# Token rows for the attention values loaded by DMA from a token-wise input, instead of transposed on TensorE

### Which function is being tuned?

```python
x = x + conv(ln_c(x))            # ln_c: normalised over the channels
t = tokens(x)                    # (B, 2304, 256)
t = t + ffn(ln_t(t))
# conv: q, k, v = 1x1 projections of ln_c(x)
energy_H = einsum('bchw,bcjw->bhwj', q, k)   # along the column
energy_W = einsum('bchw,bchj->bhwj', q, k)   # along the row
att = softmax(concatenate([energy_H, energy_W], -1), -1)
out = gamma * (einsum('bcjw,bhwj->bchw', v, att_H) + einsum('bchj,bhwj->bchw', v, att_W))
# ffn: sel = sigmoid(t @ expert_sel.T), top 2 of 32; relu(t @ keys[e]) @ values[e], weighted, added
```

### What does the change do?

The input comes in a second, token-wise layout, `x_tok` (batch, row, column, channel), made on the host. SyncE loads the column tiles of an image straight into six XT tiles (four in the place of xc); it also takes `rstd` through DRAM into RL, one factor per token in both orders. VectorE scales the column tiles before the gate. After a chunk of direction 0 is stored, ScalarE requests the row tile of that chunk into the same XT tile, and scales it four chunks later. `turn`, `keep` and xc go away, twelve more products are issued at the turn of directions, and `rank` stands ahead of the sums.

```diff
+    rows_d = x_tok.rearrange("b (n l a) w c -> b n (a w) l c", l=PAIRS, a=2)
+    cols_d = x_tok.rearrange("b h (n l a) c -> b n l a h c", l=PAIRS, a=2)
+    rstd_d = nc.dram_tensor("rstd_row", (NT,), F32, kind="Internal").ap()
# SyncE
+            def load_columns(i, n):
+                for a in range(2):
+                    d = cols_d[bass.ds(i, 1), n, :, a].rearrange("o l h c -> (o h) l c")
+                    sp.dma_start(XT[n][a * H:(a + 1) * H], d).then_inc(xt_loaded[n], 16)
             def front(i, p, both):
+                if both:
+                    sp.wait_ge(z_part[1], i * NJ)
+                    sp.sem_inc(sp_passed, 1)
+                for n in range(NCH):
+                    load_columns(i, n)
+                sp.wait_ge(rstd_ready, i + 1)
+                sp.sem_inc(sp_passed, 1)
+                sp.dma_start(rstd_d.rearrange("(t p) -> p t", p=P), sv[0][:, 3, :], allow_slow_non_contiguous=True).then_inc(rstd_out, 16)
+                sp.wait_ge(rstd_out, i * 16 + 16)
+                sp.sem_inc(sp_passed, 1)
+                sp.dma_start(RL[:, 1], rstd_d.rearrange("(r p) -> p r", p=L), allow_slow_non_contiguous=True).then_inc(rstd_in, 16)
+                by_w = rstd_d.rearrange("(h r a) -> a h r", h=H, a=2)
+                for a in range(2):
+                    sp.dma_start(RL[a * H:(a + 1) * H, 0], by_w[a], allow_slow_non_contiguous=True).then_inc(rstd_in, 16)
                 if not (isinstance(i, int) and i == B - 1):
                     ...
# GpSimd
                 pool.wait_ge(var_ready, i + 1)
+                if both:
+                    pool.wait_ge(rstd_out, i * 16)
# TensorE (turn and its calls go)
                     if o == 1:
+                        keep_warm(bank[4], 12)
                         pe.wait_ge(z_col, i * NJ + NJ)
-                        turn(1, 0)
+                        if both:
+                            pe.wait_ge(rank_used, i)
                     for n in range(NCH):
-                        if n + 1 < NCH and (o, n) != (0, 0):
-                            turn(o, n + 1)
                         attend(o, n)
# ScalarE (keep and the copies into xc go)
+                def scale_rows(n):
+                    if n == 0:
+                        act.wait_ge(rstd_in, i * 48 + 48)
+                    act.wait_ge(xt_loaded[n], i * 48 + 48)
+                    for l in range(PAIRS):
+                        last = nc.scalar.activation(XT[n][:, l], XT[n][:, l], ACT.Copy, scale=RL[:, 1, n * PAIRS + l:n * PAIRS + l + 1])
+                    last.then_inc(xt_ready[1], 1)
                 def store_z(n):
                     ...
+                    d = rows_d[bass.ds(i, 1), n].rearrange("o p l c -> (o p) l c")
+                    act.dma_start(XT[n], d).then_inc(xt_loaded[n], 16)
+                for n in range(NCH):
+                    store_z(n)
+                    if n >= LAG:                                  # LAG = 4
+                        scale_rows(n - LAG)
+                for n in range(NCH - LAG, NCH):
+                    scale_rows(n)
# VectorE, between the maxima and choose_top
+                dve.wait_ge(rstd_in, i * 48 + 48)
+                for n in range(NCH):
+                    dve.wait_ge(xt_loaded[n], i * 48 + 32)
+                    tt(XT[n], XT[n], RL[:, 0, n * PAIRS:(n + 1) * PAIRS].rearrange("p (l o) -> p l o", o=1).broadcast_to([L, PAIRS, C]),
+                       ALU.mult).then_inc(xt_ready[0], 1)
```

More of the change, by code:

```diff
@@ L17, with build @@
 PAGE = P
-def build(nc, x, Wq, bq, Wk, bk, Wv, bv, gamma, expert_sel, keys, values, out):
+def build(nc, x, x_tok, Wq, bq, Wk, bk, Wv, bv, gamma, expert_sel, keys, values, out):
     B, C, H, W = x.shape
@@ L78, in build @@
         owner_all = ctx.enter_context(nc.sbuf_tensor("owner_all", [P, NPAGE], F32))
-        X0, xn, xc = (three_at[:, k * XN:(k + 1) * XN].rearrange("p (c t) -> p c t", c=CH) for k in range(3))
+        X0, xn = (three_at[:, k * XN:(k + 1) * XN].rearrange("p (c t) -> p c t", c=CH) for k in range(2))
         X = [X0, sb("X1", [P, CH, NT])[:]]
@@ L85, in build @@
         PT = [sb(f"PT{o}", [L, H // 2, L]) for o in range(2)]
-        XT = sb("XT", [L, 2, PAIRS, C])
+        last_two = sb("last_two", [L, 2, PAIRS, C])
+        first_four = three_at[0:L, 2 * XN:2 * XN + 4 * PAIRS * C].rearrange("p (n l c) -> p n l c", n=4, c=C)
+        XT = [first_four[:, n] for n in range(4)] + [last_two[:, n] for n in range(2)]
+        RL = sb("RL", [L, 2, H // 2])
         R = sb("R", [P, NT])
@@ L172, in build @@
         normed = sem("normed")
-        xc_ready = sem("xc_ready")
         qk_done = sem("qk_done")
@@ L194, in build @@
         rsum_in = sem("rsum_in")
-        xt_turned = [sem(f"xt_turned{o}") for o in range(2)]
+        xt_loaded = [sem(f"xt_loaded{n}") for n in range(NCH)]
+        rstd_out = sem("rstd_out")
+        rstd_in = sem("rstd_in")
         xt_ready = [sem(f"xt_ready{o}") for o in range(2)]
@@ L244, in build @@
         THIRD = TPB // 3
+        LAG = 4
         SENT = 16 * THIRD * TOPK
@@ L579, in front @@
                     last.then_inc(shifted, 1)
[L581 to L594, removed]
                 def attend(o, n):
-                    pe.wait_ge(xt_ready[o], i * NJ + 2 * n + 2)
+                    pe.wait_ge(xt_ready[o], i * NCH + n + 1)
                     for c in range(CH):
@@ L603, in attend @@
                         for l in range(PAIRS):
-                            last = nc.tensor.matmul(bank[k % 4][:, l * L:(l + 1) * L], XT[:, n % 2, l, c * P:(c + 1) * P],
+                            last = nc.tensor.matmul(bank[k % 4][:, l * L:(l + 1) * L], XT[n][:, l, c * P:(c + 1) * P],
                                                     PT[o][:, n * PAIRS + l, :], start=True, stop=True)
                         last.then_inc(z_part[o], 1)
-                pe.wait_ge(xc_ready, i + 1)
-                turn(0, 0)
                 if both:
                     rank(i - 1)
-                turn(0, 1)
-                if both:
-                    pe.wait_ge(rank_used, i)
                 for o in range(2):
@@ L618, in front @@
                     for l in range(H):
-                        last = nc.tensor.matmul(bank[6][0:H, (1 + o) * P:(1 + o) * P + W], pick[:, H - 1 - l:2 * H - 1 - l],
+                        last = nc.tensor.matmul(bank[5][0:H, (1 + o) * P:(1 + o) * P + W], pick[:, H - 1 - l:2 * H - 1 - l],
                                                 PT[o][:, l // 2, (l % 2) * W:(l % 2 + 1) * W], start=(l == 0), stop=(l == H - 1))
@@ L632, in front @@
                             pe.wait_ge(sums_kept, i + 1)
-                            nc.tensor.transpose(bank[6][:, 0:P], SC[:], ident[:]).then_inc(sums_turned, 1)
+                            nc.tensor.transpose(bank[5][:, 0:P], SC[:], ident[:]).then_inc(sums_turned, 1)
             def back(i, p):
@@ L689, in front @@
                         sigmoid(i - 1)
[L691 to L694, removed]
                 for k in range(NJ):
@@ L719, in store_z @@
                                        bank[k % 4][:, 0:CT].rearrange("p (w h) -> p w h", h=H)).then_inc(z_col, 1)
-                keep(0, 0)
-                keep(0, 1)
+                    d = rows_d[bass.ds(i, 1), n].rearrange("o p l c -> (o p) l c")
+                    act.dma_start(XT[n], d).then_inc(xt_loaded[n], 16)
                 act.wait_ge(sums_ready, i * 2 + 2)
@@ L725, in front @@
                     act.wait_ge(rsum_out, i * 16)
[L726 to L735, removed]
+                nc.scalar.copy(SC[0:W, 0:H], bank[5][0:W, P:P + H])
+                nc.scalar.copy(SR[:], bank[5][0:H, 2 * P:2 * P + W]).then_inc(sums_kept, 1)
+                for n in range(NCH):
[4 more added lines that the diff above has]
+                    scale_rows(n)
             def back(i, p):
@@ L979, in front @@
                 dve.wait_ge(sums_turned, i + 1)
-                tt(SR[:], SR[:], bank[6][0:H, 0:W], ALU.add).then_inc(sums_added, 1)
+                tt(SR[:], SR[:], bank[5][0:H, 0:W], ALU.add).then_inc(sums_added, 1)
                 dve.wait_ge(sums_added, i + 1)
@@ L1323 @@
     b, c, h, w = arrays["in_x"].shape
+    tok = np.ascontiguousarray(arrays["in_x"].transpose(0, 2, 3, 1))
+    arrays["in_x_tok"] = tok
+    args.insert(1, nc.dram_tensor("in_x_tok", tok.shape, mybir.dt.from_np(tok.dtype), kind="ExternalInput").ap())
     out = nc.dram_tensor("out_dram", (b, h * w, c), F32, kind="ExternalOutput").ap()
```

### Where does the old version spend its time?

One profiled execution on the slowest core, in us unless ns is written; L12 is line 12 of the kernel. 1 busy time (PEld: TensorE's weight loads), 2 busy tenths in 40 slices (PEclk: granted clock), 3 DMA queues, 4 the chain that ended last, 5 costly groups with the idle time before them and its releaser, 6 DMA issues. The chain is left out here.

```text
span 1580.4 us, 28857 instructions
## 1 busy us (share of the span) xinstructions
PE 1322.9 (84%) x10004; PEld 1111.7 (70%) x10005; DVE 877.0 (55%) x2584; ACT 641.4 (41%) x1299; POOL 685.0 (43%) x674
## 2 busy tenths in 40 slices
PE   3879899989989989989989989780399789898880
PEld 3468688678768759759768768660399778787880
DVE  4504864864774764773774775553155455555452
ACT  0533443445345265155255254210255455454440
POOL 6010107207306305503602611706377777777773
PEclk9779989979989979989989988985699899999995
DMA  4996103103203012112212201612576899999976
GB/s 170 423 383 282 61 11 135 71 3 129 84 3 121 35 63 99 55 63 82 72 62 70 85 1 47 187 28 88 186 226 225 332 333 336 345 357 374 348 297 256
DMA packets 67268, 257.92 MB, mean 163 GB/s; under 512 B 15296, under 2 KB 19744, under 8 KB 61728
## 3 DMA queue, kind: packets, MB, share of 16 engines
q1 hardware_dynamic: 28464, 114.04, 21.2%
q0 software_dynamic: 31776, 123.45, 20.2%
q10 hardware_dynamic: 6912, 18.88, 3.0%
HBM read 113.51 MB, written 142.66 MB: 162 GB/s over the span
## 5 line engine op out<-in xcount | busy, mean ns | idle before, releaser
L359 POOL DMA_INDIRECT slots_dram<-x2t,slot x288 | 285.1, 990 | 536.6 <-DVE slot L885 451.3
L1141 POOL DMA_INDIRECT y_dram<-ybuf,y_to x320 | 322.5, 1008 | 117.8 <-issue 61.6
L1177 PE MATMUL bank<-three_at,hT 128*128 x640 | 172.0, 393 | 44.1 <-DVE ybuf L1274 44.0
L1274 DVE SCALAR_TENSOR_TENSOR ybuf<-bank,weight,pages_in 128x256 f32<-128x256 f32 x320 | 144.5, 480 | 77.7 <-PE bank L1177 77.6
L604 PE MATMUL bank<-PT,XT 96*128 96x96 f32 x1536 | 183.3, 274 | 0.0
L1167 PEld LDWEIGHTS bank<-xT,key 128*128 128x128 f32 x1280 | 172.1, 196 | 8.9 <-ACT xT L1206 0.2
L604 PEld LDWEIGHTS bank<-PT,XT 96*128 96x128 f32 x1536 | 177.8, 192 | 0.4
L1167 PE MATMUL bank<-xT,key 128*128 128x128 f32 x1280 | 172.7, 279 | 0.0
L1177 PEld LDWEIGHTS bank<-three_at,hT 128*128 128x128 f32 x640 | 110.8, 195 | 60.8 <-issue 50.6
L514 PE MATMUL bank<-below,ones_b 128*128 128x512 bf16 x400 | 130.2, 457 | 14.4 <-DVE QK L936 14.4
L433 PE MATMUL bank<-Z,wvT 128*128 128x384 f32 x384 | 134.7, 500 | 8.4 <-DVE X L795 6.9
(11 more groups left out here) (178 smaller groups left out, 2125.7 us busy)
## 6 DMA issues: line engine op xcount, KB each, us to landing
slots_dram<-x2t POOLq DMA_DIRECT2D x18, 2340.0 KB, 30.0
pages_in<-slots_dram SPq DMA_DIRECT2D x80, 520.0 KB, 5.5
y_in<-y_dram SPq DMA_DIRECT2D x48, 768.0 KB, 8.4
out_dram<-o_out ACTq DMA_DIRECT2D x48, 384.0 KB, 6.3
three_at<-in_x SPq DMA_DIRECT2D x4, 2304.0 KB, 8.5
X<-in_x SPq DMA_DIRECT2D x4, 2304.0 KB, 8.4
R<-rsum_row SPq DMA_DIRECT2D x8, 1152.0 KB, 7.5
y_dram<-ybuf,y_to POOLq DMA_INDIRECT x320, 5.3
```

Of the source, the lines that this page charges most:

```text
L359: nc.gpsimd.indirect_dma_start(out=slots_d, out_offset=bass.IndirectOffsetOnAxis(ap=slot[:, t, k:k + 1], axis=0), in_=x2t[:, t, :], in_off ...
L1141: nc.gpsimd.indirect_dma_start(out=y_d, out_offset=bass.IndirectOffsetOnAxis(ap=y_to[:, u % UN:u % UN + 1], axis=0), in_=ybuf[:, u % UN, : ...
L1177: nc.tensor.matmul(bank[4 + (2 * k + h) % 4][:, 0:C], hT[:, k % XP, h, :], vals_sb[:, bass.ds(es[h], 1), :], start=True, stop=True).then_i ...
L1274: stt(ybuf[:, u % UN, :], bank[4 + u % 4][:, 0:C], weight[:, r, u % PG:u % PG + 1], pages_in[:, r, u % PG, 0:C], ALU.mult, ALU.add).then_i ...
```

### What were the times without the change?

| what | value |
| --- | --- |
| time, median of 3 runs | 1583.99 us (1582.25 to 1585.59) |
| profiled execution, its own time | 1582.34 us |
| its span in the profile | 1580.4 us |
| busy: TensorE / its weight loads | 84% / 70% |
| busy: VectorE / ScalarE / GpSimd | 55% / 41% / 43% |
| `turn`, transposes (L592) | 768, 106.5 us busy |
| `attend`, products (L604) | 1536, 183.3 us busy |
| `keep`, copies of XT (L711) | 192, 104.2 us busy |

### Did it help?

The kernel now needs 3.2% more time.

The changed kernel takes 1633.36 us (median of 3, 1628.26 to 1638.87) against 1583.99 us: a ratio of 1.032, with a 95% interval of 1.0286 to 1.0354. It is slower by 49 us, where 12 us of gain were forecast. The profiled executions differ by 1626.4 - 1580.4 = 46.0 us.

The account below looks back on a forecast made before the run. The prediction took TensorE to set the pace of attention in a middle image. From 1584 us it took 22 us won in seven images and added 10 us lost in image 0: 1572 us, range 1550 to 1594.

Parts of the forecast that it names:

- the 10 us for image 0: Start of the run, image 0: about 10 us of the fill's delay outlast the slack before its tokens are kept.
- the gain of 22 us in the seven images behind it: Images after image 0: 3.1 us per image remain as gain, about 22 us over seven images.
- TensorE is rid of the transposes, and the projection of a middle image starts about 5 us earlier.: TensorE, middle image: twelve turnings, about 12.5 us, go; the projection starts about 5 us earlier than 635.29 us.
- The twelve extra products: TensorE, middle image: the added products fall into a wait that is there anyway.
- Six scalings on VectorE cost 7.5 us ahead of the gate, the slots come 3.0 us later, and 3.1 us per image remain.: VectorE, middle image: 1.25 us per scaling; rank product, sums, slots and sends start 3.0 us later.
- the 6.08 us of idle time on GpSimd: GpSimd, middle image: idle time before the next image's rstd, behind the sends; less 3.0 us it leaves 3.1 us.
- The fill starts 20 to 25 us late, and about 10 us of it outlast the slack; row loads and scaling replace the turnings.: GpSimd, image 0: the fill, begun at 34.78 us before, waits behind column loads and the rstd round trip.
- The other side was to come from slow four-byte transfers.: Slower case: fill 40 us later, VectorE waits for factors, 30 us lost against 14 us won, 1600 us; slower's chance 0.20.

### Why was the prediction wrong?

The forecast was 1572 us, 12 us less than before, and 1633.36 us were measured, 49 us more. Two terms of its sum failed: the 10 us for image 0, and the gain of 22 us in the seven images behind it. **The main cause is image 0: its row tiles are loaded while GpSimd's fill of the slots is running, and the DMA engines serve one 1-KB packet of rows for each fill packet of 18.7 KB.** From 126 to 175 us the fill's queue moved 1142 packets and the rows' queue 1131, but 18.98 MB against 1.11 MB; a row tile came every 16 us, TensorE stood 40.6 us for scaled rows, and the projection of image 0 started 39.0 us late, of 46.0 us in all between the two profiled executions. With the fill's packets cut to 9,360 bytes, and nothing else changed, the tiles came 9 us apart, the waits fell to 9.0 us, and the kernel took 1612.18 us (a single run, in which one tile fewer met the fill). On a kernel whose VectorE scales the column tiles later, behind the hits, the same cut took the time from 1592.92 to 1568.45 us, over four runs each (ratios 1.0082 and 0.9899 to the kernel before).

- *TensorE is rid of the transposes, and the projection of a middle image starts about 5 us earlier.* Right: from the maxima to the projection it took 52.46 us instead of 57.29 us, although TensorE stood 4.80 us for the hits. The twelve extra products did lie in a wait that was there anyway, nearly all of them: in image 4 they ran from 664.49 to 667.24 us, and ScalarE stored the last chunk of direction 0 until 666.79 us.
- *Six scalings on VectorE cost 7.5 us ahead of the gate, the slots come 3.0 us later, and 3.1 us per image remain.* The scaling measured 6.9 us and the slots came 3.6 us later behind the maxima (29.9 instead of 26.3 us). The step that failed is the end of the sum, that the 6.08 us of idle time on GpSimd less 3.0 us remain as a gain. It counted only the delay of the slots. In image 4 the sends also took 1.6 us longer (48.0 against 46.4 us), and the part from `rstd` to the next maxima 2.6 us longer (46.70 against 44.07 us), of which 2.3 us are the spreading of `rstd` on TensorE (5.21 against 2.94 us), with the granted clock at 0.56 from 705 to 712 us after TensorE's stand for `rstd`. With the 3.6 us of the slots that is 7.8 us, more than the 6.08 us of idle time could take. Why the sends took longer stays open. The seven images went from 123.6 to 124.3 us each; 22 us of gain became 4.9 us of loss. Moving the scaling behind the hits, into a wait that VectorE has anyway, brought them to 119.3 us each and the kernel to 1592.92 us.
- *The fill starts 20 to 25 us late, and about 10 us of it outlast the slack; row loads and scaling replace the turnings.* The 10 us measured 39.0 us at the projection of image 0. The late start itself was near: it was 27.1 us, and a late fill alone, put into the kernel before, cost 15 us (1596.95 us). The step that failed is that the row loads replace the turnings at no price. They are requested at 113 to 122 us, while the fill runs from 62 us to about 176 us. Begun at its old time, 34.78 us, it ran until about 146 us in the kernel before, so it would have met the row loads even then, only for a shorter time. No run here has the row loads with the fill at its old time, so how the 39 us divide between its length and its late start stays open.
- *The other side was to come from slow four-byte transfers.* The store of `rstd` in four-byte pieces did hold SyncE for 16.5 us in image 0 and 13.9 us in a middle image, but the factors were in place when VectorE came to the scaling. They counted only as the larger part of the late start of the fill.

The two causes are separate: with half packets and the scaling behind the hits together the kernel took 1568.45 us, about 16 us under the kernel before (ratio 0.9899). The gain that the removed transposes could give was there; it was lost in two places that were not on TensorE.

The Trainium skill, "DMA: Bandwidth & Descriptors", section "Queues, rings and completion order", states that each DMA engine goes round the queues it has work for, one packet at a time. The trace agrees: 1142 packets against 1131. It agrees as well with the fill cut into pieces of 1,040 bytes, of which four went in a packet: 1030 packets of the fill against 1029 of column tiles from 165 to 178 us. The same page of the Trainium skill, section "Issuing engines are not separate DMA queues", states that transfers of ScalarE, SyncE and GpSimd run on the same engines, and that issuing from several of them saves only the time to issue. The trace agrees: a request cost ScalarE 0.32 us, and issuing the rows from another engine than the fill didn't keep them clear of it.

### What carries over to other kernels?

Before a small transfer is put on the path of an engine, look at what else is queued on the DMA engines at that moment, in every image and above all in the first: its price here went with its packet count and with the length of the other queue's packets, and not with its bytes alone. Extra work on an engine with idle time belongs into a wait that ends late (here behind the hits), since ahead of the gate it delayed a chain through TensorE, back through VectorE and on to GpSimd. When a chain's slack is spent in the sum, go once round the whole loop, as several parts of it can grow at the same time.

### What did the runs show of the hardware?

- Two queues with unequal packets shared the engines by packets and not by bytes: a 384-KB row tile in 1-KB packets took 16 us, 9 us and 5 us beside fill packets of 18,720 bytes, 9,360 bytes and about 4 KB.
- A packet need not be one contiguous piece: pieces of 1,040 bytes went four to a packet (10656 packets for 43.13 MB).
- Cutting the fill into 1,040-byte pieces was bad for the fill: GpSimd stopped for 48.69 and 35.01 us between two issues, the engines moved 334 instead of 407 GB/s from 70 to 118 us, and the fill, started at 61 us, was done by 222 us instead of about 176 us.
- A store of 2304 single four-byte values, 9 KB in all, held its issuer for 13.9 us in a middle image, though the profile has its packets only in the first 3 us or so (707.8 to 711 us). The loads that read the factors back took about 3 us from issue to landing.
